# A decoder layer on one core: new orders in the last cross stage and at the start of each round, and sooner tile loads

### What is the reference?

```python
# 1. linear attention with squared scores; chunked in the reference, the same as causal (q k)^2
A = (q @ k.T / sqrt(F)) ** 2 * causal;  o = (A @ v) / (A.sum(-1) + EPS)
x = layernorm(x + o @ Wo)
# 2. cross attention: keys and values from ctx_1024, queries from x; causal softmax
x = layernorm(x + softmax(mask(Q @ K.T / sqrt(256))) @ V)
# 3. mixture of experts, top 1
gates = softmax(x @ w_red @ wg_n.T);  idx = argmax(gates);  score = max(gates)
h = gelu(x @ W1[idx] + b1[idx]);  x = layernorm(x + score * (h @ W2[idx] + b2[idx]))
```

### What was edited?

Rounds: TensorE transposes the next x first, then the last group of heads, then the first half of o_n; the query product comes before the second half of o_n; the first key chunk is made before W_o and the second after the first scores. VectorE follows that order, and copies the first key chunk before it adds the attention output.

Last cross stage: GpSimd no longer waits for the scattered rows to land (`rows_free` is gone; VectorE waits on `rows_stored` before it writes the rows again), and no longer makes the W1 low parts of experts 6 and 7, which VectorE now splits in the setup. The page bookkeeping comes before the attention output is added; the four score tiles are handled singly; the W2 low halves are spread one at a time; the first variance comes after `probs_T(1)`; ScalarE waits for the variance after three W2 high halves, then does three more before the softmax. TensorE's first expert steps are unrolled, so that the third W1 product comes before the first W2 product.

Tile loop: a page's load waits for `o_var` of the tile six before (the variance, after which nothing reads the page's buffer) in place of `o_ready` (the normalised result). One page of the DRAM rows is filled by a GpSimd DMA instead of SyncE's.

```diff
     G_FIRST = SETUP + 8 + 6 + GROUPS - 1
-    X_JOB, Q_JOB, WO_JOB, CTX_JOB, SETUP_CTX = 1, 1 + 2 * CK, 7, 15, 10
+    X_JOB, Q_JOB, WO_JOB, CTX_JOB, SETUP_CTX = 0, 2 + CK, 8, 15, 10
     HI = 2 * CK
...
         plan = sb("plan", [P, 6, E])
...
         var_ready, rstd_ready = sems("var_ready rstd_ready")
-        gate_diff, gate_exp, rows_stored, rows_sent = sems("gate_diff gate_exp rows_stored rows_sent")
+        gate_diff, gate_exp, rows_stored = sems("gate_diff gate_exp rows_stored")
         hot_ready, ranked, slot_ready, routed, cleared, filled = sems("hot_ready ranked slot_ready routed cleared filled")
...
             sp.wait_ge(cleared, 2)
-            sp.dma_start(x2_rows.rearrange("(t p) c -> p t c", p=P),
-                         xr[:, 0:1, :].to_broadcast([P, SORTED, ROW])).then_inc(filled, 16)
+            sp.dma_start(x2_rows[0:(SORTED - 1) * P].rearrange("(t p) c -> p t c", p=P),
+                         xr[:, 0:1, :].to_broadcast([P, SORTED - 1, ROW])).then_inc(filled, 16)
             with sp.Fori(0, ROUNDS - 1) as i:
...
             def fetch(i, c):
...
                 if not (isinstance(i, int) and i * XG + c < XG):
-                    sp.wait_ge(o_ready, i * XG + c + 1 - XG)
+                    sp.wait_ge(o_var, i * XG + c + 1 - XG)
                 row = sp.value_load(row_of[0:1, part(i * XG + c, 1)], min_val=0, max_val=(SORTED - 1) * P)
...
             sp.wait_ge(ordered, 1)
-            sp.wait_ge(rows_stored, 16 * TT * ROUNDS)
+            sp.wait_ge(rows_stored, 16 * TT * ROUNDS + 16)
             for c in range(EARLY):
...
             sp.dma_start(b2_halves[0:2].rearrange("r (e n) -> r e n", e=E).bitcast(F32), bias_rows[:, :, HID:BIAS]).then_inc(b2_back, 16)
-            sp.wait_ge(rows_stored, 16 * TILES)
+            sp.wait_ge(rows_stored, 16 * TILES + 16)
             for c in range(EARLY, XG):
...
                 nc.gpsimd.memset(kept_before[:], 0.0).then_inc(route_consts, 1)
-            nc.gpsimd.memset(unused[:], 0.0).then_inc(rows_sent, 1)
             pool.wait_ge(route_consts, 12)
...
             nc.gpsimd.memset(token, NOWHERE).then_inc(cleared, 1)
+            pool.wait_ge(cleared, 2)
+            nc.gpsimd.dma_start(x2_rows[(SORTED - 1) * P:SORTED * P], xr[:, 0, :]).then_inc(rows_stored, 16)
             nc.gpsimd.memset(seg[:], 1.0).then_inc(route_consts, 1)
...
                         bounds_check=last_slot, oob_is_err=False).then_inc(rows_stored, 16)
-
-            def rows_free(b):
-
-                landed = fixed(pool, waited, (b + 1) * (16 * TT))
-                pool.wait_ge(batch_consts, 3)
-                pool.wait_ge(rows_stored, landed)
-                nc.gpsimd.memset(unused[:], 0.0).then_inc(rows_sent, 1)
...
                 sorted_rows(i)
-                rows_free(i)
             power(2 * ROUNDS)
-            for e in range(2 * ROUNDS, E):
-                low_half(0, e)
             power(2 * ROUNDS + 1)
...
-            for e in range(2 * ROUNDS, E):
-                high_half(0, e)
             def high_half_2(e):
...
                 high_half_2(e)
+            act.wait_ge(var_ready, 4 * ROUNDS + 2)
+            for e in range(3, 6):
+                high_half_2(e)
             softmax(ROUNDS)
-            for e in range(3, E):
+            for e in range(6, E):
                 high_half_2(e)
...
             def gelu(i, c):
...
-            def transposed(src):
-
-                for k in range(CK):
+            def transposed(src, chunks=range(CK)):
+
+                for k in chunks:
                     bank, job = g_slot()
...
                 g, s = g_jobs(i), s_jobs(i)
-                sums_done = heads_T(i, GROUPS - 1)
                 pe.wait_ge(x_loaded, i * 16 + 32)
                 x_done = transposed(x_in)
-                wait_emptied(sums_done)
-                o_done = transposed(o_n)
+                sums_done = heads_T(i, GROUPS - 1)
+                wait_emptied(sums_done - 1)
+                transposed(o_n, [0])
                 wait_emptied(x_done)
                 to_columns(w_in["q"], xT)
+                wait_emptied(sums_done)
+                o_done = transposed(o_n, [1])
+                k_done = to_columns(w_in["k"], xT, [0])
                 wait_emptied(o_done)
                 to_rows(w_o, yT)
-                k_done = to_columns(w_in["k"], xT)
-                to_rows(w_in["v"], xT, [0, 1])
                 wait_emptied(k_done)
                 scores(0)
+                to_columns(w_in["k"], xT, [1])
+                to_rows(w_in["v"], xT, [0, 1])
+                scores(1)
                 to_rows(w_in["v"], xT, [2, 3])
                 half_done = keys(i, 0)
-                scores(1)
                 last_key = keys(i, 1)
...
             g, s = g_jobs(ROUNDS), s_jobs(ROUNDS)
+            transposed(o_n, [0])
             sums_done = heads_T(ROUNDS, GROUPS - 1)
...
             wait_emptied(sums_done)
-            o_done = transposed(o_n)
+            o_done = transposed(o_n, [1])
             keep_clock(4)
...
             to_rows(w_o, yT)
-            keep_clock(12)
+            pe.wait_ge(full_ready, 1)
+            full_before()
+            keep_clock(8)
             half_done = keys(ROUNDS, 0)
...
             last_key = keys(ROUNDS, 1)
-            pe.wait_ge(full_ready, 1)
-            full_before()
             keep_clock(3)
-            exps = cross_scores(last_key, [2, 3])
+            exps = cross_scores(last_key, [2]) + 1
             done = probs_T(exps, 0)
-            keep_clock(5)
+            cross_scores(last_key, [3])
             cross_out(0, done)
...
             done = probs_T(exps, 1)
-            keep_clock(8)
+            keep_clock(5)
             cross_out(1, done)
...
             tile_T(0, 2)
+            pe.wait_ge(g_empty, g.value(g.at))
+            hidden_T(0, 0)
+            tile_T(0, 3)
+            up(0, 2, known, (3,))
+            pe.wait_ge(b2_back, 16)
+            pe.wait_ge(w2_halved, E)
+            down(0, 0, known)
             pe.wait_ge(experts_known, 1)
             list_by(av_bank, 0, page_e[:, 0:1]).then_inc(listed, 1)
-            pe.wait_ge(g_empty, g.value(g.at))
-            pe.wait_ge(b2_back, 16)
-            pe.wait_ge(w2_halved, E)
-
-            step(0, 0, known, (3,))
+            hidden_T(0, 1)
+            tile_T(0, 4)
+            up(0, 3, known, (4,))
             pe.wait_ge(routed, 1)
-            step(0, 1, known, (4,))
+            down(0, 1, known)
...
-            def cross_out(n):
+            def cross_out(n, more=True):
...
                 dve.wait_ge(g_empty, g.value(g.at))
-                variance(n)
+                if more:
+                    variance(n)
             def low_halves(experts):
...
-            def order_pages():
+            def count_before():
...
                 dve.wait_ge(g_empty, g.value(g.at))
+
+            def order_pages():
+
                 own(nc.vector.tensor_tensor(place[:, 3:4], page_col[:, 2:3], place[:, 1:2], ALU.subtract))
...
             heads_T(2)
+            dve.wait_ge(w1_loaded, 16)
+            for e in range(2 * ROUNDS, E):
+                halved((w1_hi[:, e], w1_lo[:, e]), w1_lo[:, e].bitcast(F32)).then_inc(w1_halved, 1)
             attend(0, 3)
...
                 g, s, chain = g_jobs(i), s_jobs(i), Jobs(LINKS, first, i)
-                heads_T(GROUPS - 1)
                 split(i + 1, 0)
                 split(i + 1, 1)
-                copied(yT, [0, 1])
+                heads_T(GROUPS - 1)
+                copied(yT, [0])
                 odd_heads(i + 1, 0)
                 odd_heads(i + 1, 1)
+                copied(yT, [1])
+                copied(k_all, [0])
                 dve.wait_ge(res_loaded, i * 16 + 16)
...
                 attn_out(1)
-                copied(k_all, [0])
                 normalised(x1, i * 2, 0, x1_ready)
...
                 attend(i + 1, 0)
-                dve.wait_ge(rows_sent, i + 1)
+                dve.wait_ge(rows_stored, i * (16 * TT) + 16)
                 rows(i, 0)
...
             g, s, chain = g_jobs(ROUNDS), s_jobs(ROUNDS), Jobs(LINKS, first, ROUNDS)
+            copied(yT, [0])
             heads_T(GROUPS - 1)
-            copied(yT, [0, 1])
+            own(nc.vector.tensor_tensor(two_rows[:], ident[:, 0:1], ident[:, 1:2], ALU.add))
+            nc.vector.tensor_scalar(ones_r, ones[:], two_rows[:, 0:1], None, ALU.mult).then_inc(ones_ready, 1)
+            copied(yT, [1])
+            bookkeeping()
+            full_pages()
             dve.wait_ge(res_loaded, ROUNDS * 16 + 16)
...
             attn_out(1)
+            count_before()
             normalised(x1, 2 * ROUNDS, 0, x1_ready)
...
             normalised(x1, 2 * ROUNDS, 1, x1_ready)
+            cross_scores([0])
+            order_pages()
+            cross_scores([1])
+            columns(1)
             low_halves([0])
-            cross_scores(range(2))
-            columns(1)
-            bookkeeping()
-            full_pages()
```

(27 more changed lines are left out.)

### What did one profiled run look like?

How to read it: one execution, slowest core, us unless ns; L and a number is a source line. 1 busy time by engine, 2 the same in 40 slices (tenths; PEclk the granted TensorE clock), 3 DMA queues, 4 the chain that set the end, 5 groups by cost and what they waited for, 6 DMA issues and landing times.

```text
span 412.4 us, 8179 instructions
## 1 busy us (share of the span) xinstructions
PE 356.7 (86%) x2681; PEld 270.1 (65%) x2682; DVE 253.0 (61%) x733; ACT 147.5 (36%) x179; POOL 132.3 (32%) x192
## 2 busy tenths in 40 slices
PE   6979969999979999979999987579859999999970
PEld 6754638765757765758765766558748888878870
DVE  3572326785477795477794474858755655656661
ACT  2335512345441335541445552014213233333320
POOL 2062210203264213264213273500062343343442
PEclk9999979999999999999999999669869999999996
DMA  8988001110003110001100029101011121121100
GB/s 267 336 287 256 2 1 52 51 52 2 1 2 102 51 51 0 0 0 64 38 0 0 0 69 347 45 0 47 23 51 42 53 62 62 51 69 53 29 21 1
DMA packets 23017, 27.22 MB, mean 66 GB/s; under 512 B 1936, under 2 KB 19883, under 8 KB 22996
## 3 DMA queue, kind: packets, MB, share of 16 engines
q1 hardware_dynamic: 21124, 22.73, 17.5%
q0 software_dynamic: 1872, 4.22, 2.8%
HBM read 19.64 MB, written 8.22 MB: 68 GB/s over the span
## 4 chain that ended last, share of the span: by engine, by line
PE 54%; DVE 19%; issue 8%; DMA 6%; ACT 6%; POOL 4%; SPq 1%; DVEq 0%; POOLq 0%; ACTq 0%
PE bank L671 10%; PE s_banks L743 10%; PE bank L758 8%; PE s_banks L870 5%; DMA at_space<-x_rows 4%; PE bank L813 4%; PE bank L893 4%; ACT at_space L522 3%; PE s_banks L788 2%; DVE at_space L1243 2%; PE bank L826 2%; DMA x_rows<-xr,slot_i 2%; DVE mx L1219 2%; PE bank L767 2%; PE bank L663 1%
## 5 line engine op out<-in xcount | busy, mean ns | idle before, releaser
L522 ACT ACTIVATE at_space<-s_banks 128x2048 f32<-128x2048 f32 x40 | 75.2, 1879 | 93.9 <-PE s_banks L743 93.9
L383 POOL TENSOR_SCALAR_AFFINE_SELECT at_space<-at_space 128x512 f32<-128x512 f32 (+1 forms) x56 | 38.5, 702 | 121.5 <-ACT at_space L522 121.5
L743 PE MATMUL s_banks<-work 32*128 32x128 f32 (+3 forms) x512 | 45.8, 460 | 0.9 <-ACT at_space L522 0.4
L758 PE MATMUL bank<-at_space,work 128*32 128x128 f32 (+3 forms) x512 | 38.9, 446 | 6.6 <-POOL at_space L383 6.5
L489 POOL DMA_INDIRECT out<-tok,put x23 | 23.9, 1037 | 56.0 <-DVE tok L1522 54.8
L758 PEld LDWEIGHTS bank<-at_space,work 128*32 128x32 f32 x512 | 15.3, 111 | 32.2 <-issue 17.8
L743 PEld LDWEIGHTS s_banks<-work 32*128 32x128 f32 x512 | 22.3, 183 | 13.1 <-issue 5.9
L589 ACT ACTIVATE tok<-s_banks 128x512 f32<-128x512 f32 x23 | 13.8, 599 | 38.9 <-PE s_banks L875 38.9
L1161 DVE COPY batch_space<-bank 128x512 f32<-128x512 f32 x16 | 11.1, 692 | 25.9 <-PE bank L758 25.9
L394 POOL TENSOR_TENSOR rstd<-ve,half 128x2 f32<-128x2 f32 x16 | 11.4, 716 | 46.4 <-DVE ve L1183 46.3
L445 POOL DMA_INDIRECT x_rows<-xr,slot_i x16 | 18.9, 1183 | 14.0 <-DVE slot_i L1298 9.8
(11 more groups left out here) (240 smaller groups left out, 840.9 us busy)
## 6 DMA issues: line engine op xcount, KB each, us to landing
work<-in_x SPq DMA_DIRECT2D x8, 512.0 KB, 3.6
w_lo<-in_L_ffn_W SPq DMA_DIRECT2D x1, 4096.0 KB, 17.4
at_space<-in_L_ffn_W SPq DMA_DIRECT2D x4, 1024.0 KB, 11.7
x_rows<-xr SPq DMA_DIRECT2D x1, 2967.0 KB, 13.4
at_space<-x_rows SPq DMA_DIRECT2D x23, 129.0 KB, 2.0
work<-in_ctx SPq DMA_DIRECT2D x4, 512.0 KB, 3.3
out<-tok,put POOLq DMA_INDIRECT x23, 2.6
at_space<-in_L_attn_Wq SPq DMA_DIRECT2D x1, 256.0 KB, 2.8
```

Source lines behind the costliest of these rows:

```text
L383: ins = nc.gpsimd.affine_select(out=diag, in_=diag, compare_op=ALU.is_ge, fill=zero, base=0, pattern=[[0, diag.shape[1]], [1, P]], channel ...
L522: nc.scalar.activation(at[:, unit % 5 * STRIPS:(unit % 5 + 1) * STRIPS, :], s_space[:], ACT.Square, scale=float(F) ** -0.5).then_inc(s_tak ...
L743: last = nc.tensor.matmul(s_bank[a][:, col:col + L - j * P], k_all[rows, chunk, j * P:(j + 1) * P], q_of[parity][rows, chunk, j * P:L], st ...
L758: last = nc.tensor.matmul(av_bank[32 * a:32 * a + 32, j * P:L], v_ext[:, j, head_of(hg, a), :], at[:, unit * STRIPS + a, col:col + L - j * ...
```

### How fast was the old version?

| what | value |
|---|---|
| time, median of 3 | 414.19 us (412.36 to 416.35) |
| the profiled execution: its time / its span | 414.16 us / 412.4 us |
| TensorE busy (matmul) | 356.7 us, 86% of the span |
| VectorE busy | 253.0 us, 61% |
| ScalarE busy | 147.5 us, 36% |
| GpSimd busy | 132.3 us, 32% |
| chain that ended last, by engine | PE 54%, DVE 19%, issue 8%, DMA 6%, ACT 6%, POOL 4% |
| mean granted clock of TensorE | 0.953 of full speed |

### What was expected?

Chains of small steps bound the last cross stage and tile loop, TensorE the rounds before. Gains 12.5 + 5.5 + 1.5 less 1.0 make 18.5 us: 414.2 becomes about 395.7, called 396, range 391 to 403 us (8 in 10).

### Did it help?

The kernel now needs 4.5% less time.

The changed kernel took 395.60 us (median of 4; 394.33 to 397.58), the kernel before 414.81 us (median of four, the first three among them): a ratio of 0.9545, 95% interval 0.9506 to 0.9584, 19 us less. The profiled execution took 397.58 us, the longest of the four, with a span of 395.8 us; the span before was 412.4 us, so the two traces differ by 16.6 us.

The account below looks back on a forecast made before the run.

Parts of the forecast that it names:

- the tile loads: Tile loop: loads start about one 4 us step sooner, recovering 5.5 us of TensorE's 6.4 us wait in nine tiles.
- the landed rows: Last cross stage: GpSimd no longer stands for rows a DMA is still writing; 3.4 us of 4.9 us counted.
- the page bookkeeping: Last cross stage: bookkeeping that held TensorE 4.7 us moves to where VectorE waits for the output product; 3.5 us gained.
- the W2 low halves: Last cross stage: one fewer before the second normalisation gains 1.2 us; the last three, moved between earlier steps, 4.4 us.
- the rounds: Three rounds: x^T fills TensorE's 0.9 us wait for VectorE's copy at each start; 0.5 us each, 1.5 us gained.
- the cost in the setup: Setup: halving two W1 experts on VectorE costs perhaps 1 us.
- The strongest way to the other side: Low halves still fill VectorE, low clock lasts, cross stage gives nothing, each round costs 2 us: 415 us in all.

### Why was the prediction right in the time and wrong in some of its parts?

The prediction was 395.7 us by its sum, 396 by its word, 391 to 403 as its range, and faster by over 1% at 0.93; 395.6 us was measured. The two stretches that it named, the last cross stage and the tile loop, are where the time came from. In the sum the mechanism was right for the tile loads, the landed rows and the page bookkeeping; it failed for the W2 low halves and for the rounds, and the cost in the setup was put too low. That the sum came so close is luck, as these errors cancelled. The loads gave some 3 us more than counted, and taking the split of two W1 experts out of the last cross stage gave 1.6 to 2.5 us, for which the sum had nothing; the low halves, counted at 5.6 us, cost nothing when they were put back, the rounds (1.5 us counted) gave nothing, and the setup cost about 2 us more than counted.

The stretches named here are cut at two events of every trace: the start of the last product of the linear attention, and the transposes of tile 5, the first tile whose rows need the routing of the last sequence. The cross stretch lies between them, the loop behind the second. Two traces with the same code from the last product on, the changed kernel's and that with the old order of the rounds, bound what a stretch varies by.

**The main cause.** Two things together made the kernel faster: tile loads that start at the variance of the tile six before, and a last cross stage in which VectorE and GpSimd no longer stand between the last attention product and the routing. The loads alone, one line in the kernel before, gave 9.2 us (405.2 us in all, ratio 0.978, interval 0.970 to 0.986). From the last product to the end the trace of the changed kernel is 20.1 us shorter, 13.3 us of it in the cross stretch (73.16 to 59.85 us), and 8.8 us came with the loads alone. Putting back GpSimd's wait for landed rows makes this way to the end 3.0 to 3.8 us longer (399.7 us in all, for 395.6), putting the page bookkeeping back among the score tiles 2.4 to 3.3 us (398.7 us in all), and putting the split of W1 back behind the rounds 1.6 to 2.5 us. Some 2 to 3 us are not assigned to a part: the score tiles handled singly and TensorE's new order of the first expert steps lie in them, and no run put these back. Such runs need not add up to the whole.

**The tile loads: mechanism right, the term too small.** The prediction took the 6.4 us that the matmuls waited, as 5.5 us. The loop became 8.7 us shorter when the loads were changed alone. The number stood in the same view of the kernel before: the weight loads in front of the transposes waited 8.7 us in ten tiles. In one tile of the kernel before, the weight load and the matmul both start at 336.98 us, the first after 0.97 us of idle time and the second after 0.74: a matmul's end is modelled in the profile, and the idle time read behind it came out short. The Trainium skill, in Perfetto Trace Analysis, Identifying the Most-Contended Engine, says of another reading, how close TensorE is to its limit, that matmul busy time is no good measure since matmuls are pipelined, and that MFU and the busy share of the weight loads are to be used instead. What this trace shows is on waits: 8.7 against 6.4 us, with 8.7 us measured.

In the changed kernel the loop gave 6.8 us of these 8.7. Most of the difference lies in its first step: behind a wait of 1.88 us for the last sequence's rows it took 5.4 us at a granted clock of 0.69, and 3.9 us at full clock with the loads changed alone. Why the clock fell there is open: with GpSimd's wait put back TensorE waited 2.30 us at this place, and the clock stayed full.

**The landed rows: right, 3.4 us counted, 3.0 to 3.8 measured.** The count took the second half's sum, which VectorE does in the meantime, off the 4.9 us for which GpSimd stood; with the wait put back the first norm came 3.9 us later. The delay grows along the chain, to 5.0 us at the slots and 4.4 to 5.4 us in the cross stretch; the loop, whose first step then runs at full clock, gives 1.5 to 1.6 us back.

**The bookkeeping: right, 3.5 us counted, 2.4 to 3.3 measured.** In the cross stretch it was 3.9 to 4.9 us, and the loop gave 1.4 to 1.6 us back in the same way. At its new place its 2.3 us (251.1 to 253.4) end just before VectorE adds the attention output at 253.5, so it is almost free.

**The W2 low halves: this step failed.** It said that the last three low halves hold TensorE 4.4 us and that another pair costs 1.2, 5.6 us in all. With all of them back at their old places, and TensorE's new order of steps kept, the cross stretch grew by 0.9 us, no more than it varies by, and the time was 394.9 us. The 4.4 us wait in front of the first W2 product was real, and 2.2 us of it were back in that run; but another chain ran beside it and, in the changed kernel, ended as late: slots, four scatters (293.3 to 299.2 us), landing (301.0), load and transposes of tile 5 (304.8). Once one wait has gone the other binds. The prediction priced a wait by its own length and did not follow what else had to be ready at the next step. What TensorE's new order gave by itself no run shows.

**The rounds: this step failed; nothing came of them.** It counted a gain of 1.5 us for three rounds. A round is 61.4 us in the new order and 61.3 in the old, and with the old order back the kernel took 397.2 us at the same ratio of 0.954. The 0.9 us wait for VectorE's copy, which the transposes of x^T were to fill, came back as a 1.2 us wait for the split of x^T, which the prediction named and still gave a gain to. The first scores do start 2.8 us sooner in a round (12.1 for 14.9 us after the end of the last attention product), but the end of the round waits 1.18 us for the masks as before.

**The setup: cost 1 us by the prediction, about 3 us by the traces.** No run shows the 1 us, and the prediction gave no row for it. The last attention product starts at 242.7 to 246.4 us in five kernels with the split of W1 on VectorE in the setup, and at 239.7 to 241.5 us in three without it. VectorE's split slows GpSimd's masks from 1.22 to 2.20 us; TensorE waits 3.75 us for 2.76, and its product then takes 3.9 to 4.5 us for 2.4 to 3.5. In the changed kernel, where it took 4.5 us, the granted clock was 0.50; at full clock it took 2.4 us. The first part of this cost was missed: the prediction named VectorE's halving alone, and it was GpSimd that was held, and TensorE behind it. As a trade it is even: with the split back behind the rounds the kernel took 396.1 us, since there it slows VectorE's norms.

The three stretches of the traces give +3.5 - 13.3 - 6.8 = -16.6 us (the first is the setup and the rounds), where the prediction had +1.0 - 1.5 = -0.5, -12.5 and -5.5; the medians differ by 19 us.

**The strongest way to the other side** was that the low halves and the low clock leave the cross stage as long as it was and the rounds lose 2 us each. The low clock did last in a part (0.72 between 280 and 298 us), but the cross stretch fell by 13.3 us, and the rounds lost 0.1 us each.

### What carries over to other kernels?

Read a TensorE stall for loaded data off the weight loads' row and not the matmuls'; the two differed by a third here. Before a wait is priced, ask what else must have arrived at the next step: of the waits taken out here, the two on the one chain to the routing, 4.9 and 4.7 us long, paid 2.4 to 3.8 us each, and the one beside it paid nothing. When a change is priced by a stretch of the trace, follow it to the end: here the loop gave back some 1.5 us of what the cross stretch had lost. Work that is moved to an engine's idle time can still slow the engine that works beside it: look at the neighbour's rows at the new place and not only at the mover's.

### What did the runs show of the hardware that was not expected?

VectorE and GpSimd slowed each other down in these rows, in both directions. VectorE's rounding of 128x1024 took 1.12 us for 0.68, its subtraction 1.61 for 1.22, and a pair of norms 2.44 for 0.73; GpSimd's masks took 2.20 for 1.22, in all five kernels with VectorE's split beside them and in none of the three without. The Trainium skill, GPSIMD Engine Reference, Key points, says that GpSimd shares its SBUF interfaces with VectorE and contends with VectorE's instructions that have two SBUF inputs or run in a two-port mode; the subtraction, which has two such inputs, agrees, and in which mode the rounding and the norms ran no run here shows. The rows give a size: a factor of 1.3 to 3.3.

GpSimd's issue of an indirect scatter is stretched as well: 0.97 us alone, and 2.04 us beside one low half of VectorE, in the timeline of the changed kernel:

```profile
293.20 1.22 DVE L1244 TENSOR_TENSOR at_space<-at_space,work 128x1024 fp32r<-128x1024 f32 x1
...
293.29 2.04 POOL L445 DMA_INDIRECT x_rows<-xr,slot_i  x1 [13.63 <-DVE slot_i L1299]
...
295.64 0.97 POOL L445 DMA_INDIRECT x_rows<-xr,slot_i  x1 [0.30 <-issue]
```

The stretch goes where the low halves go: with three of them back behind the slots the first scatter took 1.04 us and the two beside them 1.58 and 1.97. On a chain that goes through such scatters, these subtractions were better put elsewhere.
